# Spreading the direct reciprocals with 128-row products, and an earlier split of the first half

## The diff under test

Three things differ. The stationary matrix of the spreading product was 32 rows of BCR, and the moving one 32 rows of DW2; now both have all 128 rows. GpSimd makes four stationary matrices (BC4) once per pair, each BCR with all rows but its 32 set to zero, in memory that DN uses later; ScalarE's cast of BCR at the start is dropped. And `parts(0)` comes after slot 4 on VectorE instead of after slot 5.

```diff
+    a[:, CQT:CQT + 4] = r[:, None] // 32 == np.arange(4)
...
+        with nc.sbuf_tensor("BC_TILES", [P, 4 * P], F32R) as tiles:
+            pass
         DN = sb("DN", [P, 2, C])
...
-        BCR = sb("BCR", [P, P], F32R)
+        BCR = sb("BCR", [P, P])
...
-        BCF = qaf[:, 0:P]
+        BC4 = tiles[:, :].rearrange("p (x n) -> p x n", x=4)
...
-            return {5: [("parts", 0, 0)], 7: [("parts", 1, 0)], 20: [("divide", 0, 0), ("divide", 0, 1)],
+            return {4: [("parts", 0, 0)], 7: [("parts", 1, 0)], 20: [("divide", 0, 0), ("divide", 0, 1)],
...
-            load(BCF, cst[:, CBC:CBC + P], s_loadc)
+            load(BCR[:, :], cst[:, CBC:CBC + P], s_loadc)
...
                 for pair in range(PAIRS):
                     pp = img * PAIRS + pair
+                    pool.wait_ge(s_plo, pp * TY * NC + units_of(1))
+                    pool.tensor_tensor(BC4, bc(BCR[:, :].rearrange("p (o n) -> p o n", o=1), [P, 4, P]),
+                                       bc(CO[:, CQT:CQT + 4].rearrange("p (x o) -> p x o", o=1), [P, 4, P]),
+                                       ALU.mult).then_inc(s_one, 1)
...
-            act.activation(BCR[:, :], BCF, ACT.Copy).then_inc(s_seta, 1)
...
-                dve.wait_ge(s_dhi, pp * 7 + 2 + k)
+                dve.wait_ge(s_dhi, pp * 7 + 1 + 2 * k)
...
-                            dve.wait_ge(s_dhi, pp * 7 + 1)
+                            dve.wait_ge(s_dhi, pp * 7 + 2)
...
-                x = c % 4
-                MM_(PS[:, 7, :], BCR[32 * x:32 * x + 32, :], DW2[32 * x:32 * x + 32, c // 4, :], start=True,
-                    stop=True).then_inc(s_bc, 1)
+                if c == 0:
+                    pe.wait_ge(s_one, pp + 2)
+                MM_(PS[:, 7, :], BC4[:, c % 4, :], DW2[:, c // 4, :], start=True, stop=True).then_inc(s_bc, 1)
```

More of the change, by code:

```diff
@@ L78 @@
 CSC = CROW + 32
-CBC = CSC + 6
+CQT = CSC + 6
+CBC = CQT + 4
 E_RMS, E_DEN, E_GN, L_XS0, L_RMS, MINUS, CNUM = range(7)
@@ L766, in _ @@
             act.activation(I16[:, :], ident, ACT.Copy).then_inc(s_seta, 1)
-            act.activation(BCR[:, :], BCF, ACT.Copy).then_inc(s_seta, 1)
             act.activation(VEC[:, 7, :], VEC[:, 6, :], ACT.Ln, bias=const(E_GN)).then_inc(s_seta, 1)
-            act.wait_ge(s_seta, 3)
+            act.wait_ge(s_seta, 2)
             act.activation(VEC[:, 7, :], VEC[:, 7, :], ACT.Exp, scale=-0.5).then_inc(s_seta, 1)
@@ L1012, in vectors @@
             def vectors():
-                dve.wait_ge(s_seta, 4)
+                dve.wait_ge(s_seta, 3)
                 link(V.tensor_tensor(VEC[:, 7, :], VEC[:, 7, :], VEC[:, 3, :], ALU.mult))
@@ L1789, in _ @@
                 if img == 0:
-                    pe.wait_ge(s_seta, 4)
+                    pe.wait_ge(s_seta, 3)
                 for pair in range(PAIRS - 1):
```

## The program it belongs to

```python
# layer 0: x = x + linear attention (softmax q and k, 4 heads of 32) of _gn(x), with an RMS norm before and after
# layer 1: x = x + conv_ref(_gn(x))
qkv = _conv1x1(x, w_qkv)                       # 256 -> 768 channels
dw = conv(qkv, w_dw, 5x5, padding 2, groups=768)
agg = einsum('goi,bgihw->bgohw', w_pw, dw in 96 groups of 8)
ms = concatenate([qkv, agg], axis=1)           # "direct" heads, then "aggregated" heads
t = ms.reshape(B, 64 heads, 24, hw).transpose(0, 1, 3, 2)
q, k, v = relu(t[..., :8]), relu(t[..., 8:16]), t[..., 16:]
v = pad(v, one more column of ones)
kv = einsum('bhnd,bhne->bhde', k, v)
out = einsum('bhnd,bhde->bhne', q, kv)
out = out[..., :-1] / (out[..., -1:] + 1e-15)  # the division by the denominator
proj = _conv1x1(out, w_proj)                   # then a batch norm with fixed statistics
```

## Where the time went without the edit

| | before |
|---|---|
| time, median of 2 runs | 904.83 us (903.05 to 906.61) |
| profiled execution: its time | 907.38 us |
| its span, slowest core (core 2) | 905.6 us; all cores 893.5 to 905.6 us |
| mean granted TensorE clock, core 2 | 0.951 |
| PE busy | 759.7 us (84%) |
| DVE busy | 631.4 us (70%) |
| ACT busy | 472.3 us (52%) |
| POOL busy | 228.0 us (25%) |
| chain that ended last | PE 63%, DVE 19%, issue 6%, ACT 6% |

### One profiled run, no edit

How to read it: one execution, slowest core, us unless ns; L and a number is a source line. 1 busy time by engine, 2 the same in 40 slices (tenths; PEclk the granted TensorE clock), 3 DMA queues, 4 the chain that set the end, 5 groups by cost and what they waited for, 6 DMA issues and landing times.

```text
span 905.6 us, 27196 instructions; the slowest of 8 cores (893.5 to 905.6 us)
## 1 busy us (share of the span) xinstructions
PE 759.7 (84%) x11842; PEld 444.0 (49%) x11842; DVE 631.4 (70%) x1053; ACT 472.3 (52%) x739; POOL 228.0 (25%) x311
## 2 busy tenths in 40 slices
PE   0688794898998999899889879489899899889986
PEld 0356442464545646444465654246454464644454
DVE  5899668775794656779558976777568565666944
ACT  0687594655564264335448749465457425442541
POOL 0769967400000200000049606740000030000001
PEclk9999796999999999989899999699999999999999
DMA  8132440025553022756239000002454401154426
GB/s 249 60 129 53 104 139 1 1 69 121 123 121 114 1 47 63 207 142 156 86 115 287 4 2 1 0 1 69 115 120 112 132 1 27 45 130 116 118 89 186
DMA packets 58325, 82.78 MB, mean 91 GB/s; under 512 B 6880, under 2 KB 35424, under 8 KB 57184
## 3 DMA queue, kind: packets, MB, share of 16 engines
q1 hardware_dynamic: 58208, 81.06, 33.6%
HBM read 31.12 MB, written 13.11 MB: 49 GB/s over the span
## 4 chain that ended last, share of the span: by engine, by line
PE 63%; DVE 19%; issue 6%; ACT 6%; DMA 2%; SPq 1%; POOL 1%; POOLq 0%; DVEq 0%; ACTq 0%
PE PS L1689 14%; PE PS L1592 12%; PE PS L1708 5%; PE PS L1539 4%; PE PS L1777 4%; PE PS L1521 3%; PE PS L1616 3%; DVE CT L1155 3%; PE PS L1786 3%; PE PS L1458 2%; PE PS L1673 2%; PE PS L1549 2%; PE PS L1500 2%; DVE ST L1052 2%; DMA XN<-in_x 1%
## 5 line engine op out<-in xcount | busy, mean ns | idle before, releaser
L1689 PE MATMUL PS<-CT,CW 64*32 64x512 f16 x5760 | 181.1, 383 | 12.8 <-issue 8.0
L730 POOL TENSOR_TENSOR QAH_SPLIT<-QA,QAH_SPLIT 128x512 fp32r<-128x512 f32 x16 | 21.0, 1313 | 567.5 <-ACT QAH_SPLIT L958 567.5
L1155 DVE COPY CT<-CT 32x2176 f16<-32x2176 f16 x192 | 137.9, 718 | 6.0
L1689 PEld LDWEIGHTS PS<-CT,CW 64*32 64x32 f16 x5760 | 77.6, 92 | 95.8 <-issue 39.2
L1592 PE MATMUL PS<-XN,W 128*128 128x512 f16 x528 | 115.3, 379 | 5.0 <-DVE QKV L1167 3.3
L1167 DVE SCALAR_TENSOR_TENSOR QKV<-PS,QKV 128x512 f16<-128x512 f32 x96 | 65.6, 690 | 51.6 <-ACT QKV L893 30.3
L893 ACT ACTIVATE QKV<-PS 128x512 f16<-128x512 f32 x96 | 57.0, 598 | 55.3 <-PE PS L1592 47.9
L1592 PEld LDWEIGHTS PS<-XN,W 128*128 128x128 f16 x528 | 51.0, 98 | 68.6 <-DVE QKV L1167 4.8
L1267 DVE SCALAR_TENSOR_TENSOR X<-PS,VEC,X 128x512 f32<-128x512 f32 x64 | 46.0, 747 | 33.4 <-PE PS L1708 33.4
L1708 PE MATMUL PS<-QAH_SPLIT,PA 128*128 128x512 f32 x192 | 56.1, 439 | 12.5 <-DVE QAH_SPLIT L1135 10.1
L1521 PE MATMUL PS<-DIRECT_SPLIT,PD 128*128 128x512 f32 x192 | 52.1, 414 | 2.4 <-DVE X L1267 1.2
(11 more groups left out here) (187 smaller groups left out, 1451.8 us busy)
## 6 DMA issues: line engine op xcount, KB each, us to landing
CT<-QKV SPq DMA_DIRECT2D x192, 144.5 KB, 2.7
X<-in_x SPq DMA_DIRECT2D x4, 2048.0 KB, 12.3
out_y<-X SPq DMA_DIRECT2D x16, 512.0 KB, 4.7
CW<-wc_split SPq DMA_DIRECT2D x48, 160.0 KB, 3.1
XN<-in_x SPq DMA_DIRECT2D x14, 512.0 KB, 6.1
QA<-OQ SPq DMA_DIRECT2D x32, 128.0 KB, 2.6
WPA<-in_wpa SPq DMA_DIRECT2D x16, 128.0 KB, 3.2
QA<-OK SPq DMA_DIRECT2D x16, 128.0 KB, 2.6
```

Source lines behind the costliest of these rows:

```text
L1155: V.tensor_copy(CT[to:to + 32, m, :, h, 0:NB * WP], CT[low:low + 32, m, :, h, WP:(NB + 1) * WP]).then_inc(s_cth, 1)
L1689: last = MM_(PS[32 * g:32 * g + 32, 2 * m + R, :].rearrange("p (b w) -> p b w", w=W), CW[64 * R:64 * R + 64, n % CWR, g % 2, a, dx, :], mv ...
```

## On the chip

The kernel now needs 0.68% less time.

Against the kernel before, the changed kernel has a ratio of times of 0.9932, with a 95% interval of 0.9902 to 0.9963. On 904.83 us that is 6.2 us less (3.3 to 8.9), or 898.7 us.

What follows compares the result with a forecast made beforehand. TensorE was taken to carry most of the span, stopped by VectorE where the change acts. Of 7.9 us of waits removed, some 6.5 should stay: 904.8 - 6.5 = 898.3 us, range 893.5 to 904.0 us.

Steps and rivals of the forecast that it cites:

- The split fits into VectorE's idle time: First pair, VectorE: both passes of the first half's split, put sooner, nearly fit into 1.59 us of idle time.
- The wait vanishes in every pair: TensorE's wait of 1.97 us before the second half's denominators goes in all four pairs, 7.9 us less.
- the later split moves along with it: The second half's split hangs on TensorE's own denominators and moves forward with them; its wait stays as it is.
- A product of 128 rows costs what one of 32 costs: Spreading products on TensorE: same number of columns, 496 ns now, 397 ns median for 128 rows elsewhere; no change counted.
- The path to a slower kernel: 32 all-row products on TensorE each wait 0.2 us for neighbours, 6.4 us; with GpSimd's 5.3 us, 908.6 us in all.
- What was taken off the 7.9 us: Of the 7.9 us of TensorE's waits removed, some 6.5 us were expected to stay as gain.
- GpSimd holding VectorE up: Four masked copies, about 1.31 us each, may hold VectorE up: up to 5.3 us come back, 1 us counted.
- the push of the weights' copy: VectorE's copy of the projection weights starts about 0.1 us later; nobody on TensorE wants it at once.
- the case that the gain is handed to a later wait: A later wait could take over the gain, leaving the time near 903 us.

## Looking back

### Why the prediction was right

**The main cause is the first split's place on VectorE, and nothing else in the change.** TensorE needs the PSUM bank of the first half's reciprocals for the second half's denominators, and before the change it waited 2.0 us for it in each of four pairs, 7.9 us in all, because VectorE made the split one half convolution later than it could. With only the split moved the kernel had a ratio of 0.9925 (0.9886 to 0.9965); the whole change measured 0.9932 (0.9902 to 0.9963). With only the 128-row products and the masked copies it had 0.999 (0.9957 to 1.0022), and the wait stood at 7.9 us as before. The mean span of all cores over the timed runs says the same: 902.6 us before, 896.3 us with the split alone, 902.1 us with the products and copies alone, 895.8 us with both. With the split put 2.9 us later in each pair, the wait grew by 11.6 us and the time by 15.7 us (10.0 to 21.4).

**The split fits into VectorE's idle time: right.** It was forecast to run from about 214.5 to 216.0 us, into a gap of 1.59 us that ended at 215.92 us. In the trace after, whose first pair starts 1.4 us sooner, it runs from 213.14 to 214.61 us. The 0.1 us by which it was to push the projection weights back didn't appear.

**The wait vanishes in every pair, and the later split moves along with it: right.** The row of 7.9 us is gone from TensorE's waits. The wait of the first spreading product for the second half's split was 3.2 us in all on the slowest core and is 3.0 us; the mean over the cores went from 2.5 to 3.3 us.

**A product of 128 rows costs what one of 32 costs: right.** It took 495 ns against 496 ns. The path to a slower kernel, by which each wide product would have waited 0.2 us for its neighbours to leave the array, didn't come about. No row had given the 0.2 us. TensorE starts the spreading product 0.31 us after the product ahead of it and the next one 0.43 us later, to 2 ns the same with 32 rows and with 128 (medians of over 220 cases each). The weight load stands idle 0.43 us ahead of it in both kernels, so the product of 32 rows had no earlier start to lose.

**What was taken off the 7.9 us: the amount was about right, the reason wrong.** The prediction left 6.5 of 7.9 us. It named 1 us for GpSimd holding VectorE up; the other 0.4 us would be the push of the weights' copy, four times 0.1 us. GpSimd's copies take 1.04 us, not 1.31 us, and cost nothing that the runs can show: VectorE was idle during each of the 32 copies of the profiled execution, so there was nothing to hold up. That the measured gain of 6.2 us (3.3 to 8.9) lies so near to 6.5 us is in part luck, as the interval is far wider than the 1.4 us in question. What came back was another thing: TensorE's waits called "issue" rose from 8.3 to 11.0 us a core. They rose with the early split alone (10.3 us) and not with the wide products alone (8.5 us), so they go with the earlier split. The number of these waits stayed at 13 a core; they got longer. In the first pair the change's slowest core shows the row that grew:

```profile
228.28 0.63 PE L1696 MATMUL PS<-CT,CW 64*32 64x512 f16 x14 [1.84 <-issue]
```

and the kernel before shows the same place in the program:

```profile
230.48 0.62 PE L1689 MATMUL PS<-CT,CW 64*32 64x512 f16 x13 [0.62 <-issue]
```

These are the two slowest cores; over all eight, this stop took 1.1 us in the mean before and 1.5 us after. It is in the midst of a half convolution, after about 66 of its 80 products, where the program has no semaphore wait. It ended some 2.4 us after the one packet of the instruction queue in that stretch in both traces (in the quarter us from 228.0 before, from 225.75 after). Gathers for the next convolution kept the DMA engines nearly full up to that packet; before the change they went on behind it to about 229.3 us, after it they ended with it. That the next instructions come late behind the gathers fits this in part, but it was only argued; no run took the gathers or the fetch away, and the cause of these stops stays open. The prediction had also named the case that the gain is handed to a later wait, which would leave the time near 903 us; in fact such waits took 2.7 us and left most of the gain.

**What the prediction didn't see is the clock.** Around the first and second denominators (from 4 us ahead of the first ones to 3 us behind the first spreading product) the mean granted clock was below 1.00 in 11 of 32 stretches before (8 cores, 4 pairs; at 0.92 or 0.93), and in none after. The stretch from 206.00 to 226.60 us of core 1, around the second denominators of the first pair, before and then after (length, busy us of PE, PEld, DVE, ACT, POOL, granted clock, DMA share, GB/s):

```profile
206.00:226.60 20.60, 18.42 (x441) 9.15 (x439) 12.54 (x22) 12.34 (x19) 0.00 (x0) 0.92 0.48 114
```

```profile
206.00:226.60 20.60, 19.10 (x551) 9.36 (x536) 15.29 (x27) 15.04 (x23) 0.00 (x0) 1.00 0.61 143
```

The count follows the wait and not the products: 12 of 32 with the 128-row products alone, where the wait of 2.0 us stood; 0 of 32 with the early split alone and 1 of 32 in the whole change once more, where it was gone; 32 of 32 with the wait of 4.87 us. So a wait of 2.0 us at times also cost products at half the clock: the longest product of the denominators on the slowest core was 1057 ns before (median 617) and 617 ns after. That this adds to the gain isn't shown. In the stretch of the other spreading products the clock was below 1.00 in 2 of 32 before, in 5 after and in 10 with the early split alone. Over the whole of the pairs, length times the missing share of the clock came to 9.8 us a core before and 10.0 us after, and to 9.2 and 7.9 us in the two other profiles with the early split. The Trainium skill, "TensorE: Matmul & The Clock Gate", Part 1, says that the array's clock is gated down to 1.2 GHz when the engine has been idle and up to 2.4 GHz when it is busy; this case's traces agree, with 0.50 behind the wait of 4.87 us when the split was made later.

### What to carry to other kernels

A wait on the engine that sets the end, released by one that stands idle just before, is worth close to its length in the waits table: here 7.9 us of wait gave 6.2 us (3.3 to 8.9). Look whether stops further on grow in exchange: here those in the midst of a run of products did, by 2.7 us, for a reason that stays open. When two edits come together, run each alone: here the one with most of the lines had no effect that the runs can show, and the one that moved a single entry of the schedule had all of it. For a change of under 1%, the mean span of all cores over many runs told more here than the slowest core of one execution.

### What the runs showed of the hardware

- A matrix product of 128x512 with 128 rows, three quarters of its stationary rows zero, took 495 ns; one with 32 rows took 496 ns. Their weight loads took 186 and 181 ns, and the next product started 0.43 us behind them in both cases.
- A wait of 4.87 us on TensorE that ended at 225.90 us was followed by a clock of 0.50 to 229.60 us, a mean of 0.73 to 233.00 us and 1.00 behind. With all 32 waits of that length the clock was at 0.50 when they ended or just after. With waits of 2.0 us it fell to 0.50 within 1.5 us of their end in 23 of 64 cases (11 of 32 before, 12 of 32 with the 128-row products alone); with no wait there, in none of 96.
- GpSimd wrote a 128x512 product of two broadcast inputs in 1.04 us, where its subtraction of the same size with two full inputs took 1.31 us.
